# Routing tokens to their two chosen experts in sorted tiles, instead of running all eight experts on every token

## The chip, the cores and the metric

The kernel runs on one core of one Trainium2 chip. The metric is the device time of one execution, in microseconds. TensorE is called PE here, VectorE DVE, ScalarE ACT, GpSimd POOL, and SyncE (which only issues transfers) SP.

## What is computed

The input is 8 sequences of 256 tokens with 128 features. Each of two layers is an attention part and a mixture of experts, each added to its input. Layer 0 has a gated delta-rule attention (one recurrence per head), then layer 1 has a causal softmax attention of 16 heads followed by its own MLP. Both mixtures have one shared expert and eight routed experts of which each token uses two; `rw` and `gates` are zero for the other six:

```python
# layer 0, hidden width 176
scores = softmax(xf @ gate_w.T); _, idx = top_k(scores + gate_b, 2)
h = silu((einsum('td,edh->teh', xf, w1) + b1) * (einsum('td,edh->teh', xf, w3) + b3))
y = einsum('te,ted->td', rw, einsum('teh,ehd->ted', h, w2) + b2)
# layer 1, hidden width 512
probs = softmax(x @ router_w); top_k_prob, top_k_idx = top_k(probs, 2)
for e in range(8):
    routed_out += gates[..., e:e+1] * (gelu(x @ routed_up[e]) @ routed_down[e])
x = x + shared_out + routed_out
```

## The kernel before, in words

**First part.** A software pipeline over the eight sequences (`for it in range(-2, SEQS)`) computes the delta-rule attention. In iteration `it` each engine works on sequence `i = it`, prepares `n = it + 1` and loads and convolves `f = it + 2`. The order of the work of each engine is written out by hand, and engines wait for each other only through semaphores. The last iteration (`it == SEQS - 1`) has no successors to prepare. On PE it is `solve` (L1286), `outputs` (L1299), `end_state` (L1310), `from_state` (L1323), `turn_heads` (L1344) and `project_out` (L1358); on DVE `gated` (L2005), `take_state`, `query_state`, `residual` (L2020); on POOL `weighted` (L517), `root_of_squares` and `normalise`. Between them stand the first products of the first mixture (`up_tile(0, k)`, L1393).

**Second part.** `pair_layers(it)` runs four turns; a turn is a pair of sequences, 512 tokens in four chunks of 128. The experts are dense: every expert is applied to all 512 tokens, and the gate, zero for six of eight, multiplies its output on DVE. A turn has these stages:

1. Layer 0's mixture, called f: 14 `up_tile` steps of two products of 512 columns (L1393), the products with `w2` (L1572, L1573), and 32 gated additions (L2250).
2. Two norms on two chunks each, twice, then `turn_tokens`, the projection to queries, keys and values (L1622), the rotation (L2275 to L2279), and six stages of scores `scores(u)` on PE (L1658, L1664), each followed by a row maximum on DVE (L2287).
3. The scores again, turned (L1700), exponentials on ACT (L1022), products with the values (L1723), output projection (L1773), a norm, the MLP (L1783, L1788), a norm.
4. Layer 1's mixture, called m: `route`, then nine experts `up` (L1595, four products of 512 columns) and `down` (L1605, sixteen of 128).

In the m mixture, experts 0 to 2 run in their own turn; experts 3 to 8 are put into the next turn's stages, where PE would wait (`SCORE_LATE`, `PROJ_LATE`, `MLP_LATE`). In the first turn those places are filled with idle products (`keep_busy`, L1069), or not at all. In the last turn all nine experts run at the end. `Steps.settle` makes DVE wait for its own earlier instruction where a small one depends on the one before.

## Time and profile before

| | |
|---|---|
| median of 3 runs | 1462.49 us (1462.07 to 1467.66) |
| span of the profiled execution | 1459.5 us, 27412 instructions |
| busy PE, DVE, ACT, POOL | 1289.2 (88%), 917.6 (63%), 691.8 (47%), 313.2 (21%) us |
| moved by DMA | 17.72 MB, 12 GB/s on average |

The profiled execution is one run under the profiler; its span is measured from the first to the last instruction. The profile's page gives busy time by engine, the span in 40 slices, the transfers, and the costliest groups. A PE instruction of f32 data is recorded twice (two passes), so "x32" in a PE row is sixteen products.

### The profile page before, as it was taken

Reading aid. Unit: us, or ns where it says so; the run is one execution under the profiler, and the core shown is the slowest. Engines: PE = TensorE matmul, PEld = TensorE weight load, DVE = VectorE, ACT = ScalarE, POOL = GpSimd, SP = SyncE. Lnnn points to the kernel's source line nnn. Section 1 sums busy time; section 2 is a strip of 40 time slices with the busy share of each in tenths; the row PEclk is TensorE's granted clock in tenths of the full one; section 3 lists DMA queues with packets and bytes.
Section 4 is the critical chain, followed back from the end, with each engine's and each line's share of the span. In section 5 each row is a group of like instructions: output and inputs, shape, how many; then the busy total and the mean of one; then the engine's idle time right before and its main releaser. Section 6 shows DMA issues by size and latency. Waiting matters only on the chain.

```text
span 1459.5 us, 27412 instructions
## 1 busy us (share of the span) xinstructions
PE 1289.2 (88%) x11270; PEld 915.4 (63%) x11270; DVE 917.6 (63%) x2381; ACT 691.8 (47%) x1322; POOL 313.2 (21%) x234
## 2 busy tenths in 40 slices
PE   4778899898989899888987889898998989989898
PEld 3455667676666667676774546765666657666576
DVE  6897989999999999885446234543346323453321
ACT  3656474655557474644421435234453344534442
POOL 4241432625162342624120010000000000000100
PEclk8878889898989999887997899999999999999999
DMA  2100000000000000010400000000000000000000
GB/s 81 52 2 4 2 1 12 2 12 2 12 2 12 2 2 8 2 40 2 159 4 8 1 1 1 8 1 1 8 1 8 1 1 8 1 1 2 1 8 8
DMA packets 15068, 17.72 MB, mean 12 GB/s; under 512 B 2567, under 2 KB 13216, under 8 KB 14560
## 3 DMA queue, kind: packets, MB, share of 16 engines
q1 hardware_dynamic: 12768, 14.09, 2.9%
q8 instruction: 89, 1.46, 0.4%
q0 software_dynamic: 576, 1.76, 0.4%
q10 hardware_dynamic: 1600, 0.12, 0.1%
q14 instruction: 35, 0.29, 0.1%
HBM read 13.87 MB, written 2.10 MB: 11 GB/s over the span
## 4 chain that ended last, share of the span: by engine, by line
PE 56%; DVE 30%; ACT 6%; issue 4%; POOL 3%; DMA 1%; ACTq 0%; DVEq 0%; POOLq 0%
PE ps L1595 8%; PE ps L1605 8%; PE ps L1393 6%; DVE arena L1874 5%; DVE arena L1972 4%; DVE arena L1975 4%; ACT arena L1022 3%; PE ps L1286 2%; DVE arena L2250 2%; PE ps L1228 2%; PE ps L1299 2%; PE ps L1147 2%; PE ps L1664 2%; PE ps L1700 2%; DVE arena L1945 2%
## 5 line engine op out<-in xcount | busy, mean ns | idle before, releaser
L984 ACT ACTIVATE arena<-ps 128x512 f32<-128x512 f32 x144 | 85.2, 597 | 179.1 <-PE ps L1595 179.1
L1874 DVE SCALAR_TENSOR_TENSOR arena<-ps,conv_w,arena 128x255 f32<-128x255 f32 (+2 forms) x384 | 162.5, 475 | 9.5 <-ACT arena L686 4.9
L543 POOL TENSOR_TENSOR rstd<-var_eps,half_power 128x2 f32<-128x2 f32 (+1 forms) x28 | 23.3, 833 | 606.1 <-DVE var_eps L1845 606.1
L1605 PEld LDWEIGHTS ps<-arena 128*128 128x128 f32 x1152 | 132.6, 192 | 24.8 <-issue 9.9
L1605 PE MATMUL ps<-arena 128*128 128x128 f32 x1152 | 136.9, 277 | 7.1 <-ACT arena L984 4.1
L1595 PE MATMUL ps<-arena 128*128 128x512 f32 x288 | 132.7, 606 | 0.0
L2221 DVE SCALAR_TENSOR_TENSOR arena<-ps,gates,arena 128x128 f32<-128x128 f32 x128 | 36.0, 345 | 114.7 <-PE ps L1605 114.1
L537 POOL TENSOR_SCALAR arena<-arena 32x1024 f32<-32x1024 f32 x32 | 88.5, 2765 | 52.8 <-DVE arena L1986 50.7
L1972 DVE TENSOR_TENSOR arena<-arena 128x30 f32<-128x30 f32 (+14 forms) x240 | 94.8, 395 | 7.3
L2287 DVE TENSOR_REDUCE arena<-ps 128x8 f32<-128x2048 f32 (+1 forms) x24 | 54.8, 2292 | 63.3 <-PE ps L1664 63.3
L1975 DVE TENSOR_TENSOR arena<-arena 128x30 f32<-128x30 f32 (+14 forms) x240 | 83.9, 349 | 8.2
L524 POOL TENSOR_TENSOR o_rstd<-ssq,half_power 128x16 f32<-128x16 f32 x16 | 47.0, 2939 | 193.9 <-DVE ssq L2013 193.9
L1130 PE MATMUL ps<-arena 128*128 128x256 f32 x256 | 80.2, 448 | 9.4 <-DVE arena L1874 8.0
L1595 PEld LDWEIGHTS ps<-arena 128*128 128x128 f32 x288 | 50.9, 192 | 59.9 <-issue 44.2
L665 ACT ACTIVATE arena<-ps,log_beta 128x128 f32<-128x128 f32 x256 | 72.8, 368 | 26.5 <-PE ps L1147 26.2
L2100 DVE SCALAR_TENSOR_TENSOR arena<-ps,b,arena 128x512 f32<-128x512 f32 x56 | 41.5, 749 | 64.4 <-ACT arena L817 64.3
L508 POOL TENSOR_TENSOR arena<-con,log_decay 128x512 f32<-128x512 f32 x64 | 65.4, 1040 | 36.8 <-PE ps L1147 23.0
L1286 PE MATMUL ps<-arena 128*128 128x64 f32 x512 | 66.2, 290 | 5.8 <-DVE arena L1947 5.6
L1286 PEld LDWEIGHTS ps<-arena 128*128 128x128 f32 x512 | 64.7, 206 | 10.1 <-issue 8.5
L1147 PE MATMUL ps<-arena,con 128*128 128x512 f32 x128 | 69.9, 629 | 0.0
L1022 ACT ACTIVATE arena<-ps 128x512 f32<-128x512 f32 x96 | 49.5, 602 | 36.6 <-PE ps L1700 36.6
L686 ACT ACTIVATE arena<-ps,conv_w 128x256 f32<-128x256 f32 x128 | 51.6, 486 | 29.7 <-PE ps L1130 29.1
(250 smaller groups left out, 2857.2 us busy)
## 6 DMA issues: line engine op xcount, KB each, us to landing
arena<-in_routed_up SPq DMA_DIRECT2D x1, 2048.0 KB, 9.3
arena<-in_routed_down SPq DMA_DIRECT2D x1, 2048.0 KB, 12.9
x_ln<-in_x SPq DMA_DIRECT2D x8, 128.0 KB, 2.2
arena<-in_w_mix SPq DMA_DIRECT2D x1, 1024.0 KB, 7.3
x_in<-in_x SPq DMA_DIRECT2D x8, 128.0 KB, 2.6
out_x<-x_res SPq DMA_DIRECT2D x8, 128.0 KB, 1.9
arena<-out_x SPq DMA_DIRECT2D x4, 256.0 KB, 3.1
out_x<-arena SPq DMA_DIRECT2D x4, 256.0 KB, 2.2
```

The lines of the kernel that those rows point to most:

```text
L537: pool.tensor_scalar(um[r, :, r], uc[r, :, :], -1.0, None, ALU.mult).then_inc(s["um_blocks"], 1)
L984: act.activation(hid1[half][:, i, :], ps[:, banks[i], :], ACT.Gelu).then_inc(s["mgelu"], 1)
L1022: act.activation(probsT[u % 2][:, j, :], ps[:, 4 + j, :], ACT.Exp).then_inc(s["probs_ready"], 1)
L1130: mm = pe.matmul(ps[:, PAIR_BANK[p], j * SEQ:(j + 1) * SEQ], w_mix[:, m * P:(m + 1) * P], hT3[:, f % 3, :], start=True, stop=True)
L1147: pe.matmul(ps[:, k % 2, :], beyond, gm[k % NB], start=False, stop=True, skip_group_check=True)\
L1286: mm = pe.matmul(ps[:, 5 + g, h * DH:(h + 1) * DH], um[:, VH * c + v, :], v_tok[:, c, v, :], start=True, stop=True)
L1393: mm = pe.matmul(ps[:, up_bank(p, k) + j, :], w[:, i * P:(i + 1) * P], hT0[:, :], start=True, stop=True)
L1595: pe.matmul(ps[:, banks[i], :], m_up[:, e, i * P:(i + 1) * P], hT_m, start=True, stop=True)\
L1605: mm = pe.matmul(ps[:, bank, c * P:(c + 1) * P], hid1[half][:, i, c * P:(c + 1) * P], m_down[:, e, i, :], start=(i == 0), stop=(i == HT1 - 1))
L1874: ins = dve.scalar_tensor_tensor(conv_tile(f, m)[:, sh:SEQ], ps[:, PAIR_BANK[p], j * SEQ:(j + 1) * SEQ - sh], conv_w[:, m, TAPS - 1 - sh:T ...
L1972: me.did(dve.tensor_tensor(tmp, inv[:, j + 1:BLOCK, j:j + 1].to_broadcast([P, rows, j]), inv[:, j:j + 1, 0:j].to_broadcast([P, rows, j]), ...
L1975: me.did(dve.tensor_tensor(inv[:, j + 1:BLOCK, 0:j], inv[:, j + 1:BLOCK, 0:j], tmp, ALU.subtract))
```

## The change

Both mixtures are computed only for the two chosen experts of each token. Tokens are copied to an ordered list in memory, so that all (token, expert) entries of one expert stand together, padded to tiles of 128 entries. A tile belongs to one expert, and its weights are gathered from a table in memory by row number. The number of tiles is fixed: 2 per chunk of 128 tokens and 7 for padding, whatever the routing. The work is in seven groups:

```python
GROUPS = (("f", (0,)), ("f", (1,)), ("f", (2, 3)), ("m", (0,)), ("m", (1,)), ("m", (2,)), ("m", (3,)))
```

with 15, 15, 23, 15, 15, 15 and 15 tiles, 113 in all. For a group, DVE computes from the routing the place of each entry (`places`: 15 small instructions until `slots_ready`, 26 in all). POOL then issues two indirect writes per chunk (`scatter`), one indirect read of weights per tile (`weights`, 708 or 1024 floats on each of 128 partitions, into a ring of 5 buffers), and at the end two indirect reads per chunk (`fetch`). That is 64 + 113 + 64 = 241 indirect transfers. SP loads blocks of four tiles and stores the results. The tables (about 7 MB) and the zeroed lists are written by 28 transfers of SP during the iteration `it == 0`. The shared experts remain dense.

The core of the diff: PE's steps of a tile, then POOL's transfers, then POOL's order after the first part and at the end of a turn. `LAG` is 2 for f and 1 for m, `W_RING` is 5, and in a turn `g` is 2, 3, 4 or 5.

```diff
+            def turn_tile(g, k):
...
+                pe.wait_ge(s[f"xs{b % XS_RING}"], 16 * (b // XS_RING + 1))
+                after(pe, "xT_ready", j)
+                pe.transpose(ps[:, tile_banks(g, j)[1], 0:P], xs[:, b % XS_RING, k % 4, :], ident)\
+                    .then_inc(s["T_psum"], 1)
...
+            def up_tile(g, k):
...
+                pe.wait_ge(s["xT_ready"], j + 1)
+                pe.wait_ge(s[f"w{j % W_RING}"], 16 * (j // W_RING + 1))
+                after(pe, "hid_ready", j - 1)
+                at_w = (F_W1, F_W3, F_RA, F_RB) if GROUPS[g][0] == "f" else range(0, HT1 * P, P)
+                for i, a in enumerate(at_w):
+                    mm = pe.matmul(ps[:, bank, i * P:(i + 1) * P], w[:, a:a + P], xT[:, j % XT_RING, :], start=True, stop=True)
...
+                lag = LAG[GROUPS[g][0]]
+                for k in range(lo, hi):
...
+                    up_tile(g, k)
+                    if k + 2 < TILES[g]:
+                        turn_tile(g, k + 2)
+                    if k >= lag:
+                        down_tile(g, k - lag)
...
+            def scatter(g, lo, hi):
...
+                pool.wait_ge(s["slots_ready"], g + 1)
...
+                    for slots in (slot_high, slot_low):
+                        pool.indirect_dma_start(
+                            out=sent[g], out_offset=bass.IndirectOffsetOnAxis(ap=slots[:, col:col + 1], axis=0),
+                            in_=src, in_offset=None, bounds_check=P * TILES[g] - 1, oob_is_err=False)\
+                            .then_inc(s[f"sent{g % 2}"], 16)
...
+            def weights(g, lo, hi):
...
+                    after(pool, "down_psum", j - W_RING + 1)
+                    pool.indirect_dma_start(
+                        out=w_ring[:, j % W_RING, 0:width], out_offset=None, in_=table,
+                        in_offset=bass.IndirectOffsetOnAxis(ap=row_of[:, j:j + 1], axis=0),
...
+            weights(0, W_RING, 10)
+            inverse_root("f", 2)
+            scatter(1, 0, CHUNKS[1])
+            weights(0, 10, 11)
+            inverse_root("f", 3)
+            weights(0, 11, TILES[0])
+            weights(1, 0, W_RING)
+            fetch(0)
...
+            weights(1, W_RING, 8)
+            for k, _ in A_NORMS:
+                inverse_root(k, 0)
+            weights(1, 8, TILES[1])
+            scatter(2, 0, CHUNKS[2])
+            weights(2, 0, W_RING)
+            fetch(1)
...
+                inverse_root("n6", i)
+                weights(g, in_proj, TILES[g])
+                if i > 0:
+                    fetch(g)
+                scatter(3 + i, 0, G)
+                weights(3 + i, 0, W_RING)
+                if i == 0:
+                    fetch(g)
```

The tiles of group g = 2, 3, 4, 5 run in turn 0, 1, 2, 3: `SLOTS` puts 17 (turn 0) or 11 (turns 1 to 3) tiles into the six stages of scores, three or two into "proj" and as many into "mlp". Group 0 runs partly in the last iteration of the first part (tiles 0 to 4), the rest of it and group 1 after it. Group 6 runs at the end.

**POOL, last iteration of the first part.** Rows of the kernel before: `weighted` (L517), then the two roots and normalisations (L524, L529).

```order
L537 TENSOR_SCALAR arena<-arena 32x32x32 x2
L517 TENSOR_TENSOR arena<-arena,ends 128x256 x4
L524 TENSOR_TENSOR o_rstd<-ssq,half_power 128x16
L529 TENSOR_TENSOR arena<-arena,o_rstd 128x1024
L524 TENSOR_TENSOR o_rstd<-ssq,half_power 128x16
L529 TENSOR_TENSOR arena<-arena,o_rstd 128x1024
```

The same place in the changed kernel: L699 is `scatter`, L660 `weighted`, L711 `weights`.

```order
L699 DMA sent<-h_f,slot_high 1920x128
L699 DMA sent<-h_f,slot_low 1920x128
L660 TENSOR_TENSOR arena<-arena,ends 128x256 x4
...
L711 DMA arena<-table_f,row_of 128x708 x5
L667 TENSOR_TENSOR o_rstd<-ssq,half_power 128x16
L672 TENSOR_TENSOR arena<-arena,o_rstd 128x1024
L667 TENSOR_TENSOR o_rstd<-ssq,half_power 128x16
L672 TENSOR_TENSOR arena<-arena,o_rstd 128x1024
```

Two indirect writes now stand ahead of `weighted`, and eleven transfers (six more L699 where the dots are) ahead of the first root.

**POOL, turns 0 to 1 of the changed kernel** (before, POOL issued no transfer there): scatter of group 3 (L699), weights (L711), fetch of group 2 (L725).

```order
L699 DMA sent3<-arena,slot_high 1920x128
L699 DMA sent3<-arena,slot_low 1920x128
...
L711 DMA arena<-table_m,row_of 128x1024 x5
L725 DMA arena<-made2,slot_high 128x128
L725 DMA arena<-made2,slot_low 128x128
...
L711 DMA arena<-table_m,row_of 128x1024 x10
L686 TENSOR_TENSOR rstd<-var_eps,half_power 128x2 x4
```

There are eight L699 and sixteen L725 in all; the weights of tiles 5 to 14 of group 3 come only after the sixteen.

**PE, scores of turn 1.** Before: L1658 and L1664 are `scores(u)`, L1595 `up` and L1605 `down` of one dense expert.

```order
L1658 MATMUL ps<-causal_bf,ident_bf 128x512 x4
L1664 MATMUL ps<-arena 128x128 x16
L1595 MATMUL ps<-arena 128x512 x4
L1658 MATMUL ps<-causal_bf,ident_bf 128x2x128 x4
L1664 MATMUL ps<-arena 128x256 x8
L1605 MATMUL ps<-arena 128x128 x16
L1658 MATMUL ps<-causal_bf,ident_bf 128x2x128 x4
```

In the changed kernel L1931 and L1937 are `scores(u)`, L1680 `turn_tile`, L1693 `up_tile`, L1704 `down_tile`.

```order
L1931 MATMUL ps<-causal_bf,ident_bf 128x2x128 x4
L1937 MATMUL ps<-arena 128x256 x8
L1693 MATMUL ps<-arena 128x128 x4
L1680 MATMUL ps<-con,arena 128x128
L1704 MATMUL ps<-arena 128x128 x4
L1693 MATMUL ps<-arena 128x128 x4
L1680 MATMUL ps<-con,arena 128x128
L1704 MATMUL ps<-arena 128x128 x4
L1931 MATMUL ps<-causal_bf,ident_bf 128x2x128 x4
```

Where half an expert stood, two tiles stand. The turned scores have no expert work between them any more.

## Rows read from the trace of the kernel before

**Rows 1.** Windows by stage: start:end, us, busy by engine, clock, DMA share, GB/s
```profile
701.20:744.30 43.10, 40.44 (x273) 29.97 (x272) 21.67 (x47) 19.12 (x26) 13.51 (x10) 1.00 0.35 135
744.30:776.80 32.50, 24.72 (x184) 20.36 (x182) 16.76 (x71) 2.52 (x3) 2.78 (x4) 0.97 0.05 13
776.80:860.60 83.80, 70.46 (x606) 42.63 (x607) 31.41 (x64) 28.69 (x52) 5.78 (x5) 0.85 0.00 1
860.60:1038.80 178.20, 164.06 (x1161) 111.39 (x1162) 75.81 (x234) 73.21 (x119) 9.59 (x10) 0.97 0.01 2
...
1216.10:1392.50 176.40, 161.51 (x1163) 110.14 (x1162) 75.70 (x234) 73.77 (x119) 9.60 (x10) 0.99 0.01 2
1392.50:1459.50 67.00, 63.30 (x362) 45.88 (x361) 12.55 (x52) 23.08 (x39) 0.00 (x0) 1.00 0.03 9
```

**Rows 2.** Timeline of PE, turn 1: start, us, instructions (f32 counted twice)
```profile
872.58 3.60 PE L1595 MATMUL ps<-arena 128*128 128x512 f32 x8
876.02 3.73 PE L1605 MATMUL ps<-arena 128*128 128x128 f32 x32
879.59 0.60 PE L1367 MATMUL ps<-con,h_tok 128*128 128x128 f32 x4
```

**Rows 3.** Timeline of POOL, setup: two transfers, one small power
```profile
4.43 0.70 POOL L494 TENSOR_TENSOR rstd<-var_eps,half_power 128x2 f32<-128x2 f32 x1 [3.47 <-DVE var_eps L1845]
...
35.11 0.81 POOL L480 DMA_DIRECT2D w<-in_w  x1
...
41.75 0.54 POOL L488 DMA_DIRECT2D w2r<-in_w2r  x1
```

**Rows 4.** Page, DMA issues: KB each, us to landing
```profile
arena<-out_x SPq DMA_DIRECT2D x4, 256.0 KB, 3.1
out_x<-arena SPq DMA_DIRECT2D x4, 256.0 KB, 2.2
w<-in_w POOLq DMA_DIRECT2D x1, 896.0 KB, 4.9
...
w2r<-in_w2r POOLq DMA_DIRECT2D x2, 96.0 KB, 2.6
```

**Rows 5.** Timeline of DVE: ends of a route chain, of a two-chunk norm, and a maximum
```profile
796.76 2.29 DVE L2287 TENSOR_REDUCE arena<-ps 128x16 f32<-128x2048 f32 x1 [1.84 <-PE ps L1664]
...
924.54 0.49 DVE L1838 BATCH_NORM_STATS2 stats<-arena 128x6 f32<-128x128 f32 x2
...
926.32 0.60 DVE L1851 TENSOR_SCALAR h_tok<-arena,mv,rstd 128x128 f32<-128x128 f32 x2 [0.81 <-POOL rstd L543]
...
1039.00 0.19 DVE L2054 TENSOR_REDUCE rmax<-ps 128x4 f32<-128x32 f32 x1 [1.05 <-PE ps L1545]
...
1042.33 0.19 DVE L2092 TENSOR_TENSOR gates<-score,is 128x32 f32<-128x32 f32 x1
```

**Rows 6.** Timeline, last iteration of the first part
```profile
703.94 1.18 POOL L517 TENSOR_TENSOR arena<-arena,ends 128x256 f32<-128x256 f32 x2 [19.79 <-ACT arena L775]
...
708.37 1.09 PE L1310 MATMUL ps<-arena 128*64 128x128 f32 x16
...
708.48 0.69 DVE L2005 SCALAR_TENSOR_TENSOR arena<-ps,arena 128x512 f32<-128x512 f32 x1 [1.02 <-PE ps L1299]
```

**Rows 7.** Windows: scores of turn 0 without experts, of turn 1 with them
```profile
786.00:804.00 18.00, 16.99 (x161) 10.31 (x160) 12.54 (x6) 1.57 (x4) 0.00 (x0) 0.66 0.00 1
946.50:977.80 31.30, 28.88 (x243) 18.07 (x241) 13.82 (x7) 8.46 (x15) 0.00 (x0) 1.00 0.00 1
```

**Rows 8.** Timeline of ACT, turn 0: a copy of 128 columns
```profile
778.50 0.28 ACT L1000 ACTIVATE arena<-ps 128x128 f32<-128x128 f32 x1 [1.74 <-PE ps L1622]
```

**Rows 9.** Timelines of POOL and DVE, turn 1: the same four DVE instructions twice
```profile
1014.56 1.27 POOL L602 TENSOR_TENSOR arena<-arena 128x512 f32<-128x512 f32 x1
...
1014.62 3.14 DVE L1851 TENSOR_SCALAR h_tok<-arena,mv,rstd 128x128 f32<-128x128 f32 x4 [1.12 <-POOL rstd L543]
...
1032.29 1.12 DVE L1851 TENSOR_SCALAR h_tok<-arena,mv,rstd 128x128 f32<-128x128 f32 x4 [1.13 <-POOL rstd L543]
```

More of the change, by code:

```diff
@@ L621, in _ @@
+            for i in range(PAIRS):
+                turn(i)
+            weights(LAST_GROUP, W_RING, TILES[LAST_GROUP])
+            fetch(LAST_GROUP)
         @block.scalar
@@ new lines, in hidden_of_tile @@
+            def hidden_of_tile(g, k):
+                j = TILE0[g] + k
+                h = hid[:, j % HID_RING, :]
+                if GROUPS[g][0] == "f":
+                    act.wait_ge(s["prod_done"], j + 1)
+                    act.activation(h[:, 0:2 * P], h[:, 0:2 * P], ACT.Silu).then_inc(s["hid_ready"], 1)
+                else:
+                    act.wait_ge(s["up_psum"], j + 1)
+                    after(act, "down_psum", j - HID_RING + 1)
+                    act.activation(h, ps[:, tile_banks(g, j)[0], :], ACT.Gelu).then_inc(s["hid_ready"], 1)
@@ new lines, in _, with load_table @@
+            tiles(0, 6, 11)
+            turned_f(2)
+            tiles(0, 11, TILES[0])
+            turned_f(3)
+            tiles(1, 0, 2)
+            router(2)
+            tiles(1, 2, TILES[1])
+            for h in range(2):
+                gate_shared(2, h, 6 + h)
+            for h in range(2):
+                hidden_shared(2, h)
+            tables = [2]
+            def load_table(function):
+                act.wait_ge(s["act_step"], tables[0])
+                act.activation(act_pad[:, :], act_pad[:, :], function, scale=0.0).then_inc(s["act_step"], 1)
+                tables[0] += 1
@@ L1044, in pair_layers @@
[L1044 to L1056 removed]
+                slot("proj")
+                turned(i, 2, 3)
@@ new lines, in turn @@
+                for k in range(HT1):
+                    act.wait_ge(s["fup_psum"], i * (HT1 + 1) + k + 1)
+                    act.activation(hid1[:, k, :], ps[:, k, :], ACT.Gelu, bias=a_b1[:, k:k + 1]).then_inc(s["fgelu"], 1)
+                slot("mlp")
+                turned(i, 3, 3)
+                router(3 + i)
+            act.wait_ge(s["w_c_in"], 16 * 12)
+            for i in range(PAIRS):
+                turn(i)
+            hidden_m(PAIRS - 1)
+            tiles(LAST_GROUP, 0, TILES[LAST_GROUP])
@@ L1475, in _ @@
                 if it == SEQS - 1:
-                    up_tile(0, 9)
+                    tiles(0, 2, 5)
                 if has_i:
@@ L1816, in _ @@
+                mm.then_inc(s["fup_psum"], 1)
+                slot("mlp")
+                turn_tokens(i, 3, 3, tokens_m(i), "n6")
+                route_m(i)
+            for i in range(PAIRS):
+                turn(i)
+            up_m(PAIRS - 1)
+            counts(LAST_GROUP)
+            down_m(PAIRS - 1)
+            pe.wait_ge(s["shared_added"], PAIRS)
+            tiles(LAST_GROUP, 0, TILES[LAST_GROUP])
         @block.vector
@@ L2092, in route @@
[L2092 to L2102 removed]
+                weights = rw[:, at_x:to_x, 0:E] if kind == "f" else gates[:, at_x:to_x, :]
@@ new lines, in turn @@
+                if i >= 2:
+                    dve.wait_ge(s[f"sent{(1 + i) % 2}"], 16 * SENT[1 + i])
+                norm(me, "n6", i, x, tokens_m(i))
+                slot("mlp")
+                dve.wait_ge(s["h_ready"], NORM_NO["n6", i])
+                me.did(dve.tensor_tensor(x, x, tokens_m(i), ALU.add))
+                me.settle()
+                route(me, 3 + i)
+            for i in range(PAIRS):
+                turn(i)
+            places(me, LAST_GROUP)
+            add_shared(PAIRS - 1)
```

1626 lines of the change are left out of this document (939 added, 687 removed), and 4 rows, old and new, of the table SLOTS.

## The prediction

> **What bounds the kernel now.** I read the windows by stage first. PE is busy 40.44 of 43.10 us in the last iteration of the first part and 164.06 of 178.20 in a full turn [rows 1]. The three full turns cover 860.6 to 1392.5, and the last takes 176.40; the dense mixture left for the end adds 67.00. In a full turn DVE and ACT are busy 75.81 and 73.21 us, POOL 9.59 [rows 1]. So turns are bound by PE, and most of that is expert work: four products of 512 columns take 3.60 us (0.90 each), sixteen of 128 take 3.73 (0.233 each), four transposes 0.60 (0.15 each) [rows 2]. A dense f mixture is 28 products of 512 and 76 of 128, 42.9 us; an m expert is 7.33 us, nine are 66. Four turns: 435 us.
>
> Turn 0 has no m experts inside: from its projection to the end of its router it takes 83.80 us [rows 1]. That is the attention's own chain, and what a turn comes down to if experts cost nothing.
>
> **What the change removes and adds.** An f tile is six products and a transpose, 1.55 us on PE; an m tile eight and one, 2.01. With 53 f and 60 m tiles (203 us) and the dense shared experts (4 x 6.4 and 4 x 7.3), PE has 258 us of expert work instead of 435. If PE alone decided, 177 us would go. It does not: tiles hang on POOL, which issues 241 indirect transfers in order.
>
> **The unknown price: one indirect issue on POOL.** No row shows one. From below, a plain issue takes 0.54 us; from above, the widest plain issue with one small arithmetic pass over 128 row numbers, 0.81 + 0.70 = 1.5 [rows 3]. I take 1.1, nearer the middle since a row number per partition must be read, but no power taken. Landing takes 2.2 to 3.1 us for 128 to 256 KB, 2.6 for 96 KB from POOL and 4.9 for 896 KB [rows 4]; I take 2.5 after the issue for every indirect transfer.
>
> **Pace of a tile.** DVE's copy and two products of an f tile are near 0.28 us each by the same width in the norm, 1.12/4 [rows 9]; ACT's four pieces are 0.28 us or a little more [rows 8]. `up_tile(k)` waits for the Silu of tile k-2, which ACT runs behind the gates of k-1; that adds about 0.4, so an f tile takes 1.9 when nothing else is late. An m tile stays on PE: 2.0. Cover gone, these would be 3 us and more (rival 3).
>
> **The sum, stage by stage**, against the span of 1459.5.
>
> *Up to 744.3.* The tables are written by SP under the DVE-bound first part: nothing. In the last iteration two indirect writes stand ahead of `weighted`, which began at 703.94 [rows 6]. They wait for `slots_ready`: `gated` ended at 709.2 [rows 6], PE's new fillers ahead of `outputs` move it 2.2 us, 15 small DVE instructions at 0.21 (17 took 3.5 us, an ACT wait in them [rows 5]) make 714.6, two issues 716.8, `weighted` 719.2. `end_state` had run at 708.37 [rows 6]: 10.8 us late. Everything of the second chunk is behind it: the state, `from_state`, `solve`, `outputs`. Then `places(1)` with 26 instructions stands ahead of `gated` on DVE (5.5), and the first two tiles ahead of `turn_heads` on PE (4.7). The later tiles replace `up_tile` steps of like length. Sum: +21, 765.5 instead of 744.3.
>
> *Then to turn 0.* Before, 32.5 us [rows 1]. Now, in the order in which POOL forces it: store and reload of the last pair 6, norm of pair 2 3.5; eight writes and a weight 9.9, landing 2.5; tile 10 and the norm of pair 3 5.5; a weight and its landing 3.6; four tiles 7.6; drain and store 4.5; eight fetches 8.8, the padding memsets 1.6, a weight 3.6; tile 5 of group 1 2; `places(2)` 6.5; combine 2.3; two norms of 2.4 [rows 5] 4.9; two tiles 3.8; two norms 4.9; a weight 3.6; seven tiles and drain 15.3; shared expert 8; turn 1.5. That is 110: turn 0's projection starts at 875.5 instead of 776.8. The whole f mixture of pairs 0 and 1 is then done.
>
> *Turn 0:* the 83.8, plus the shared expert of pair 3 between projection and scores (10), plus 17 f tiles in the scores. A slot is 1.8 for the scores, 2.3 for the maximum, which DVE does ahead of the products (2.29 us [rows 5]), then the last tile's chain, 8 us in all; five slots, a short one of 6 and 2.1 of scores make 48 against 18 [rows 7], +30. Six tiles in the two other places +6. 130: 1005.5.
>
> *Turns 1 to 3:* 83.8; shared expert and counts 8.7; rotations behind `places` 2.7; scores as in turn 1 before, 31.30 with 18.3 us of experts in them [rows 7], now 22 of tiles: 35.0, plus 2.5 in which the first tile is awaited (eight writes, a block loaded), against 18, +19.5; next transpose 1.4, small change in the last two places 1. 117 each. In turn 1 the sixteen fetches of group 2 stand ahead of tile 5's weights: 17.6 us, of which the slots cover 10.6: +7. 358 in all: 1363.5.
>
> *End:* last store and fetch of group 5 10.6; eight writes 8.8, block loaded 4.6 (with PE idle), copies 0.5; fifteen tiles 30, drain 1.9; store 2.6; eight fetches 8.8 and landing 2; combine 1.2; output 2.6. 74 against 67.00 [rows 1]: 1437.5.
>
> *Clock.* Scores of turn 0 without experts ran at a granted 0.66, those with experts at 1.00 [rows 7]. So idle stretches make the tiles in them slower. About 30 tiles between 744 and 876 follow stalls; at the lower of the two levels an f tile is some 2.8 us instead of 1.9. If a third of them meet it, +9.
>
> **1446.5 span, and with the 3.0 us by which the median stands over this execution, 1450 us.** The gain is 12.5 us (0.9%), out of 177 taken from PE.
>
> **A collision that speaks against it.** Four DVE instructions of one kind took 3.14 us while POOL's 1.27 us addition ran beside them, and 1.12 us when it did not [rows 9]: 2.0 us lost to 1.27 us of POOL's work, so either engine can hold the other up. In the new order DVE copies 113 transposed tiles and more products beside POOL's issues. If each of the 90 issues below had to wait out one such DVE instruction of 0.28 us, the sum would grow by 25 us and end at 1475; that is the lower part of rival 2. Before, no transfer of POOL was issued beside such work, so no row shows it for an issue. The Trainium skill (SBUF — State Buffer, "SBUF: two separate sides") states this for transfers: while DVE runs an f32 copy or tensor_scalar in its two-port mode, POOL cannot write the descriptors of a transfer, and the transfer seems blocked. By that rule, the trace's collision on an addition would be met on an issue too.
>
> **Rivals.**
> 1. *Cheap issue.* Some 90 issues lie on the path: 2 in the last iteration, 20 before turn 0, 27 in turns 1 to 3 and 16 fetches in turn 1, 25 at the end. At 0.54 us the sum falls 50: **1400**. For: plain issues [rows 3]. Against: 128 row numbers to be read.
> 2. *POOL is the bound (the slower side).* At 1.5 to 2.0 us, through its own work or held up by DVE's copies as above, 90 issues add 36 to 81: **1486 to 1531**. It decides from 1.24 us an issue, where the sum meets 1462.5. For: the collision of rows 9, power at 0.70 [rows 3]. Place: `scatter` and `fetch` ahead of `weights`.
> 3. *Chains do not overlap.* If each of the 113 tiles waits once for its own copy, activation and transfer, 0.6 us more each: **+68, 1518**. Against: two transposes ahead, lag of 2 and 1.
> 4. *Transfer bound.* 512 KB per tile at 896 KB in 4.9 us is 2.8 us a tile [rows 4]; only the last 15 run at 2.0, +12: **1462**, no change.
> 5. *PE decides after all:* stalls overlap, 1459.5 - 177 plus the turns' cover: below 1380. Against: turn 0 shows 83.8 with nothing inside.
>
> That tiles are not fewer than dense work cannot be: their number is fixed.
>
> **How the numbers follow.** Mine (issue 0.9 to 1.24) 0.38; rival 1 0.17; rival 2 0.23; rival 3 0.09; rival 4 0.08; rival 5 0.05. About 0.5%, 7 us, is what a measurement of this kernel can tell from no change. Faster: 0.17 + 0.05 + 0.31 of mine; same 0.11; slower 0.36. Range: from rival 1 with stages better packed, 1388, to rival 2 at its middle, 1510; the likeliest alone is 1430 to 1463.
>
> **What would show it.** An indirect issue in POOL's timeline at 1.1 us; `end_state` some 11 us later; turn 0's projection near 875; turns near 117 us with PE idle ahead of the first tile; the end near 74. Wrong if an issue costs much less or more, if POOL is busy without a gap through the turns, if a slot of two tiles takes over 6 us, or if the clock falls in the turns.

## The result, and the profile after

The changed kernel takes 1536.8 us (median of 4 runs, 1526.6 to 1547.3) against 1463.7 for the kernel before on the same chip: 1.049 times as long, 95% interval 1.044 to 1.055. The prediction was 1450, with a range of 1388 to 1510: it has the wrong sign, and its range misses the time by 27 us. The profiled execution took 1540.2 us, its span is 1538.1.

The page of the changed kernel, busy time by engine and, in 40 slices, the clock that was granted to PE, in tenths of full speed (9 is 90% or more); before, PE was busy for 1289.2 us (88%):

```profile
PE 1190.9 (77%) x10951; PEld 908.1 (59%) x10983; DVE 916.8 (60%) x2516; ACT 668.3 (43%) x1450; POOL 540.9 (35%) x465
...
PEclk9778898999989998975967699788778897989967
```

PE lost 98 us of busy time, not 177, since much of what is left ran at half clock. The change also drops 54 idle products, 12.1 us, that the kernel before ran just ahead of turn 0 and in it (`keep_busy`); neither the 177 nor the forecast counts them, and no run shows what their absence costs. The stages answer to [rows 1] (last iteration from the same instant; to turn 0's projection; turns 0 to 3, each to the end of its router; the end). Columns as there:

```profile
701.20:782.40 81.20, 59.91 (x376) 49.77 (x377) 31.50 (x97) 19.42 (x41) 29.16 (x25) 0.79 0.24 74
782.40:906.10 123.70, 69.08 (x388) 60.76 (x386) 46.56 (x192) 36.67 (x109) 57.16 (x59) 0.72 0.36 106
906.10:1054.50 148.40, 112.06 (x905) 85.18 (x908) 61.35 (x180) 61.34 (x151) 38.58 (x40) 0.87 0.28 82
1054.50:1194.80 140.30, 109.81 (x878) 80.41 (x879) 52.99 (x175) 46.34 (x90) 44.26 (x45) 0.79 0.26 82
1194.80:1324.50 129.70, 104.75 (x877) 76.69 (x879) 50.76 (x167) 46.32 (x90) 36.08 (x37) 0.84 0.27 85
1324.50:1447.90 123.40, 97.69 (x877) 72.72 (x879) 45.00 (x135) 46.32 (x90) 33.26 (x33) 0.90 0.29 91
1447.90:1538.10 90.20, 42.37 (x303) 38.68 (x302) 16.45 (x76) 17.25 (x37) 39.07 (x39) 0.77 0.42 135
```

| stage | before | forecast | measured |
|---|---|---|---|
| to the last output projection | 744.3 | 765.5 | 782.4 |
| to turn 0's projection | 32.5 | 110 | 123.7 |
| turn 0 | 83.8 | 130 | 148.4 |
| turns 1 to 3 | 531.9 | 358 | 393.4 |
| end | 67.0 | 74 | 90.2 |
| span | 1459.5 | 1437.5, and 9 for the clock | 1538.1 |

Every stage is longer than forecast. The clock was 0.97 to 1.00 in the full turns before [rows 1] and is 0.79 to 0.90 now. Turns 2 and 3 have the same PE work and almost the same idle time (25.0 and 25.7 us, the length less PE's busy time), and differ by 6.3 us at 0.84 and 0.90.

**POOL's issues.** Timeline of POOL in turn 2 (start, length, instruction, idle before it); the median of 53 f weights is 0.997 us, of 60 m weights 0.992:

```profile
1207.76 1.01 POOL L699 DMA_INDIRECT sent<-arena,slot_high  x1 [1.52 <-DVE slot_low L2428]
1209.08 1.00 POOL L699 DMA_INDIRECT sent<-arena,slot_low  x1 [0.30 <-issue]
...
1216.83 0.98 POOL L699 DMA_INDIRECT sent<-arena,slot_low  x1 [0.30 <-issue]
1218.12 1.04 POOL L711 DMA_INDIRECT arena<-table_m,row_of  x1 [0.30 <-issue]
```

An issue is 1.0 us, but 0.3 us pass before the next: the pitch of the queue, which is what a series costs, is 1.31 us (the mean of 161 pairs in series; medians 1.29 for writes, 1.31 for reads). The transfers, from issue to landing (median us):

```profile
arena<-sent SPq DMA_DIRECT2D x23, 256.0 KB, 4.9
...
arena<-table_m,row_of POOLq DMA_INDIRECT x60, 5.6
arena<-table_f,row_of POOLq DMA_INDIRECT x53, 4.0
...
arena<-made,slot_high POOLq DMA_INDIRECT x32, 2.5
```

**The last iteration.** PE's last `solve` in the kernel before and in the changed one, then `end_state` and tile 5 of group 0 in the changed one:

```profile
701.18 3.68 PE L1286 MATMUL ps<-arena 128*128 128x64 f32 x32
...
698.60 6.93 PE L1537 MATMUL ps<-arena 128*128 128x64 f32 x32
...
723.47 1.98 PE L1561 MATMUL ps<-arena 128*64 128x128 f32 x16 [9.34 <-POOL arena L660]
...
773.59 2.05 PE L1693 MATMUL ps<-arena 128*128 128x128 f32 x8 [3.37 <-issue]
```

`end_state` waits for `weighted` (L660), which POOL starts at 721.0, behind two writes whose slots were ready at 718.5, where 714.6 was forecast.

**The first tile.** PE in turn 2: scores of stage 0, then the first sorted block; the last row is the first product of a tile:

```profile
1214.89 1.17 PE L1937 MATMUL ps<-arena 8*128 8x128 f32 x32
1224.18 0.45 PE L1680 MATMUL ps<-con,arena 128*128 128x128 f32 x1 [8.12 <-DMA arena<-sent]
...
1225.34 1.94 PE L1693 MATMUL ps<-arena 128*128 128x128 f32 x8
```

Slots ready, eight writes, a landing and a block load come one after the other. PE waits 8.1 us, and the four products behind the wait take 1.94 us instead of 1.06: half clock (the granted clock from 1219.9 to 1239.9, shown further down, is 0.67).

**Later blocks.** SP's queue at the end (L524 loads a block of four tiles, L531 stores one):

```profile
1488.75 0.36 SPq L531 DMA_DIRECT2D made<-arena  x1
1489.15 0.51 SPq L524 DMA_DIRECT2D arena<-sent  x1
1501.97 0.36 SPq L531 DMA_DIRECT2D made<-arena  x1
1502.38 0.51 SPq L524 DMA_DIRECT2D arena<-sent  x1
```

PE's first look at those two blocks, and the products behind the first wait:

```profile
1494.98 0.33 PE L1680 MATMUL ps<-con,arena 128*128 128x128 f32 x1 [3.07 <-DMA arena<-sent]
...
1496.21 1.92 PE L1693 MATMUL ps<-arena 128*128 128x128 f32 x8
...
1507.28 0.33 PE L1680 MATMUL ps<-con,arena 128*128 128x128 f32 x1 [2.86 <-DMA arena<-sent]
```

The first two blocks were loaded together at 1471.1. Each third or later block is issued 0.4 us behind the start of a store, and that store waits until four finished tiles are there. The buffer for the block had long been free.

### The profile page after: what moved, and what is told of

It reads as the page before. It is cut to its first block, busy times and chain, and to the rows that moved or that the text cites. A ratio compares the mean times of both kernels' runs of the same rounds, so it can differ in the third digit from the quotient of the medians.

```text
span 1538.1 us, 28311 instructions
## 1 busy us (share of the span) xinstructions
PE 1190.9 (77%) x10951; PEld 908.1 (59%) x10983; DVE 916.8 (60%) x2516; ACT 668.3 (43%) x1450; POOL 540.9 (35%) x465
## 4 chain that ended last, share of the span: by engine, by line
PE 43%; DVE 28%; issue 13%; ACT 8%; DMA 6%; POOL 2%; SPq 0%; POOLq 0%; ACTq 0%; DVEq 0%
PE ps L1693 7%; DVE arena L2162 5%; DMA arena<-sent 5%; DVE arena L2260 4%; PE ps L1704 4%; DVE arena L2263 4%; PE ps L1975 2%; ACT arena L1261 2%; PE ps L1398 2%; PE ps L1479 2%; PE ps L1537 2%; PE ps L2071 2%; PE ps L1995 2%; DVE arena L2233 2%; PE ps L1381 1%
## 5 line engine op out<-in xcount | busy, mean ns | idle before, releaser
L1693 PE MATMUL ps<-arena 128*128 128x128 f32 x904 | 149.6, 318 | 46.9 <-issue 25.0
L1693 PEld LDWEIGHTS ps<-arena 128*128 128x128 f32 x904 | 134.0, 227 | 59.9 <-issue 54.4
L2472 DVE COPY arena<-ps 128x128 f32<-128x128 f32 x113 | 32.6, 288 | 179.2 <-PE ps L1680 165.5
L1680 PE MATMUL ps<-con,arena 128*128 128x128 f32 x113 | 38.0, 336 | 101.7 <-DMA arena<-sent 57.3
L1704 PE MATMUL ps<-arena 128*128 128x128 f32 x692 | 108.6, 299 | 5.7 <-ACT arena L1068 5.7
L686 POOL TENSOR_TENSOR rstd<-var_eps,half_power 128x2 f32<-128x2 f32 (+1 forms) x28 | 24.9, 891 | 228.2 <-DVE var_eps L2120 228.1
L1061 ACT ACTIVATE arena<-ps 128x512 f32<-128x512 f32 x60 | 35.8, 597 | 155.8 <-PE ps L1693 155.8
L1704 PEld LDWEIGHTS ps<-arena 128*128 128x128 f32 x692 | 98.0, 214 | 7.3 <-ACT arena L1057 4.8
L711 POOL DMA_INDIRECT arena<-table_m,row_of x60 | 59.9, 998 | 100.0 <-PE ps L1704 91.4
L2263 DVE TENSOR_TENSOR arena<-arena 128x30 f32<-128x30 f32 (+14 forms) x240 | 83.8, 349 | 8.3
L711 POOL DMA_INDIRECT arena<-table_f,row_of x53 | 53.6, 1011 | 95.2 <-PE ps L1704 87.4
L1680 PEld LDWEIGHTS ps<-con,arena 128*128 128x128 f32 x113 | 18.9, 167 | 108.0 <-issue 72.6
L1047 ACT ACTIVATE arena<-ps,arena 128x128 f32<-128x128 f32 x53 | 19.4, 367 | 125.1 <-PE ps L1693 125.1
## 6 DMA issues: line engine op xcount, KB each, us to landing
table_m<-in_routed_up SPq DMA_DIRECT2D x1, 2048.0 KB, 13.4
```

Source lines behind the costliest of these rows:

```text
L711: pool.indirect_dma_start(out=w_ring[:, j % W_RING, 0:width], out_offset=None, in_=table, in_offset=bass.IndirectOffsetOnAxis(ap=row_of[:, ...
L1680: pe.transpose(ps[:, tile_banks(g, j)[1], 0:P], xs[:, b % XS_RING, k % 4, :], ident)\
L1693: mm = pe.matmul(ps[:, bank, i * P:(i + 1) * P], w[:, a:a + P], xT[:, j % XT_RING, :], start=True, stop=True)
L1704: mm = pe.matmul(ps[:, tile_banks(g, j)[2], 0:P], hid[:, j % HID_RING, i * P:(i + 1) * P], w[:, a:a + P], start=(i == 0), stop=(i == len(a ...
L2263: me.did(dve.tensor_tensor(inv[:, j + 1:BLOCK, 0:j], inv[:, j + 1:BLOCK, 0:j], tmp, ALU.subtract))
```

## The experiments

Thirteen variants ran. All times are medians; the kernel before stayed at 1463 to 1464 us beside them.

**Loads ahead of stores.** SP's order alone:

```diff
-                    if k >= 1:
-                        store_block(g, k - 1)
-                store_block(g, BLOCKS[g] - 1)
+                    if k >= XS_RING:
+                        store_block(g, k - XS_RING)
+                for k in range(BLOCKS[g] - XS_RING, BLOCKS[g]):
+                    store_block(g, k)
```

(and for group 0: stores 0 and 1, loads of blocks 0 and 1 of group 1, store 2, load of block 2, store 3.) 

> Only SP's order changes: each block of sorted rows is loaded ahead of the store of the block three before it, not behind the store of the block two before it, and the first blocks of group 1 ahead of the last stores of group 0. Theory A (the later blocks come late because a load stands in SP's queue behind a store that waits for finished tiles): PE's waits for a block other than a group's first vanish (2.9 us, 2.4, 2.1 in turn 0; 1.1; 1.1 and 1.3; 1.1 and 0.8; 3.1 and 2.9 at the end; 5.7, 3.1 and 3.0 before turn 0), 28 us together, and with them tiles that run at half clock: 1537 falls to about 1500. Theory B (the indirect issues of POOL pace the tiles anyway, so that weights are late where blocks were): less than 10 us, above 1525.

Measured: 1496.5 us, 40 less (ratio to before 1.023, 1.018 to 1.029). Turns 0 to 3 and the end:

```profile
904.60:1037.10 132.50, 102.76 (x909) 77.21 (x910) 61.28 (x180) 61.01 (x151) 39.81 (x40) 0.95 0.31 92
1037.10:1170.10 133.00, 102.56 (x879) 76.43 (x879) 53.02 (x175) 46.34 (x90) 44.37 (x45) 0.86 0.27 87
1170.10:1289.70 119.60, 96.33 (x878) 72.15 (x878) 50.79 (x167) 46.33 (x90) 36.13 (x37) 0.91 0.29 93
1289.70:1409.30 119.60, 96.33 (x879) 72.19 (x878) 45.00 (x135) 46.40 (x90) 33.31 (x33) 0.91 0.30 94
1409.30:1493.00 83.70, 41.05 (x301) 37.22 (x300) 16.46 (x76) 17.07 (x37) 39.11 (x39) 0.76 0.46 145
```

Turn 0 came from 148.4 to 132.5, where 130 had been forecast, and turns 2 and 3 to 119.6 against 117. Before turn 0 nothing came back: its projection starts at 904.6 instead of 906.1, although block waits of 11.8 us went; weights are waited for there instead. (The waits that the expectation lists make 31 us, not 28.) Theory A holds, and the order of one queue is the largest single cause.

Most of the gain is not waiting. From turn 0 to the end PE's idle time, the length of a stage less PE's busy time, fell by 16 us, and its busy time, for the same number of products, by 28: the products ran at a higher clock once the waits were gone. Not all of the 28 belongs to the edit. Turn 2 has the same code in the changed kernel and in the run with the last iteration edited (below), and PE is busy for 104.8 us in one trace and 96.5 in the other. Turn 0 is firm: in the four traces with the old order of SP it is idle for 36.0 to 37.4 us and busy for 109.0 to 117.9, in the ten with loads first idle for 28.9 to 30.5 and busy for 101.3 to 107.7.

**Tiles later in the scores.** In turns 1 to 3:

```diff
-    {"u0": (0, 1), "u1": (1, 3), "u2": (3, 5), "u3": (5, 7), "u4": (7, 9), "u5": (9, 11), ...
+    {"u2": (0, 2), "u3": (2, 5), "u4": (5, 8), "u5": (8, 11), ...
```

> In turns 1 to 3 the eleven tiles of the scores stand in stages 2 to 5 (2, 3, 3, 3) instead of in all six (1, 2, 2, 2, 2, 2); turn 0 and the rest as before. Theory A (the spreading puts the first tile ahead of what POOL and SP have ready, 8 us of waiting in stage 0): the wait is covered by the scores and maxima of stages 0 and 1, some 5 to 6 us a turn, so 15 to 18 us less, about 1520. Theory B (what is saved there comes back, since tiles no longer hide a maximum and the scores alone run at half clock): within 5 us of 1537.

Measured: 1543.8 us (1.055, 1.049 to 1.062), 7 above, which is within the spread of the two sets of runs, so no gain: theory B. With loads first as well:

> The order of SP of loads first, and the tiles of turns 1 to 3 in score stages 2 to 5. Theory A (the first wait of 8 us is covered by the scores of stages 0 and 1, which was lost to the late blocks before): some 4 us a turn, 12 us below 1496.5, about 1484. Theory B (tiles that don't stand between two maxima leave PE idle there, and the half clock stays): no gain, within 4 us of 1496.5. If both are at work, between.

Measured: 1505.2 us (1.027, 1.021 to 1.032); turns 2 and 3 take 122.7 and 122.4 us instead of 119.6. In turn 2 the clock was 0.51 from stage 1, which has no tile, to the first tile of stage 2 (window 1203.2 to 1211.6), and theory A falls.

**Idle products in front of the waits.**

```diff
+                            keep_busy(4, 32)
                     slot(f"u{u}")
...
+            keep_busy(4, 72)
             tiles(LAST_GROUP, 0, TILES[LAST_GROUP])
```

> Idle products of PE (512 columns, 0.23 us each at full clock, written to a free bank) are put ahead of the two longest kinds of wait: 32 of them ahead of the first tile of turns 1 to 3 (waits of 8 us), 72 ahead of the first tile at the end (a wait of 18.8 us). No useful work is added or moved. Theory A (the lower clock that the records show for some 10 us after each such wait is a price of its own, about 4 us of work each): 3 x 4 + 5 = 15 us less or a little more, about 1520, and the granted clock of the stretches behind the waits at 1.00. Theory B (the waits themselves are the whole price, and what is late behind them is paced by POOL): no change, 1537, whatever the clock shows.

Measured: 1538.8 us (1.049, 1.044 to 1.055), no change. Windows of turn 2 of the changed kernel, from shortly ahead of the first wait:

```profile
1209.90:1219.90 10.00, 4.51 (x56) 3.23 (x55) 6.64 (x15) 3.26 (x6) 7.56 (x9) 0.97 0.15 48
1219.90:1239.90 20.00, 15.25 (x110) 13.02 (x111) 6.14 (x8) 3.22 (x7) 5.52 (x6) 0.67 0.61 199
```

This kernel, the same place and 10 us more:

```profile
1208.10:1218.10 10.00, 8.57 (x75) 5.02 (x74) 6.60 (x15) 3.26 (x6) 7.56 (x9) 1.00 0.17 51
1218.10:1238.10 20.00, 18.83 (x179) 14.77 (x178) 7.40 (x10) 4.09 (x9) 7.44 (x8) 1.00 0.74 238
1238.10:1248.10 10.00, 6.49 (x50) 5.06 (x49) 2.37 (x4) 1.75 (x4) 1.97 (x2) 0.84 0.58 167
```

The clock stayed at 1.00 in place of 0.67, and the tiles were quicker there. Then PE stood at the next block for 3.5 us instead of 1.1. The gain went into a wait. With loads first:

> The order of SP of the run with loads first, and the idle products of the run with fill. In the fill run the clock behind the first wait stayed at 1.00, but the tiles then only reached the next block of rows sooner and waited 3.5 us for it instead of 1.1. Theory A (the low clock costs work, and what it gave back was lost to the late blocks): with blocks in time the fill now pays, 12 to 18 us below the 1496.5 of loads first, about 1481. Theory B (the clock is no price here, the tiles are paced by POOL's weights): within 4 us of 1496.5.

Measured: 1505.2 us (1.029, 1.027 to 1.031), 9 above the run without fill, where 15 less was expected. Turn 2 took 119.0 us, turn 3 and the end 4 us more each: at the end the tiles, quicker at first, waited 0.8 and 2.7 us for weights, and the clock fell behind that wait. Neither theory as written holds. Of the 9 us some 3 stand before turn 0, where nothing differs.

**The last iteration.**

```diff
-                if it == SEQS - 1:
-                    scatter(0, 0, 1)
...
-                    scatter(0, 1, CHUNKS[0])
+                    scatter(0, 0, CHUNKS[0])
...
-            tiles(0, 5, 6)
             turn_heads(SEQS - 1, 1, 1)
             project_out(SEQS - 1, SEQS, 1, False)
-            tiles(0, 6, 11)
+            tiles(0, 5, 11)
```

> Only the last iteration of the first part: the two indirect writes that stood ahead of weighted are issued behind it, and tile 5 of group 0 stands behind the output projection of the last sequence on PE, ACT and DVE, not between its two turns (POOL issues the root for its norm before the weights of tile 8 for that). Theory A (these two places put POOL's queue on the path of the recurrence: end_state 15.1 us late, a wait of 3.4 us for weights and half-clock products behind it): the first part ends 15 to 18 us earlier and the whole is 1520. Theory B (the sorted work of groups 0 and 1 has its own chain of issues on POOL from the same start, so the time is only waited elsewhere): turn 0's projection starts within 5 us of where it did, 1533 to 1537.

Measured: 1523.6 us (1.039, 1.034 to 1.045), 13 less. Turn 0's projection starts at 894.2, 11.9 us earlier, and `end_state` follows 10.5 us behind the start of the last `solve` instead of 24.9 (19.0 to 19.8 in five other traces with the old order here and a faster `solve`). Theory A, a little smaller.

**Half of the fetches.** On top of loads first, with `slot_high` alone in `fetch` and its row used for both experts.

> The order of SP of loads first, and only the row of the higher slot of each token is fetched and used for both experts: 32 of the 241 indirect transfers are left out (the output is another one). It prices POOL's queue, whose issues stand 1.31 us apart. Theory A (an issue costs only where a wait on POOL ends last: 7 us ahead of tile 5 of turn 1 with the half clock behind it, 3.4 us ahead of the scatter at the end, 5.2 us behind the last tile, up to 5 us before turn 0): 20 to 24 us below 1496.5, about 1474. Theory B (POOL's queue is the bound): all 32 count, 42 us, 1455 or below. Theory C (issues are hidden): less than 8 us.

Measured: 1477.6 us (1.010, 1.004 to 1.017): 19 us for 32 issues, 0.6 us each, or about 14 of the 32 at the pitch of 1.31. The runs lie between 1469 and 1489, so the 19 is uncertain by several us. In the trace turn 1 took 120.2 us instead of 133.0 and the end 75.5 instead of 83.7, while turns 2 and 3 took 6 us more together, and nothing changed before turn 0. So an issue costs where it stands ahead of something that is waited for, in turn 1 and at the end. That is theory A, just below its 20 to 24 us.

**POOL's order.** On top of loads first and the last-iteration edit:

```diff
                     normalise(i, 0)
+                if it == SEQS - 1:
+                    scatter(1, 0, CHUNKS[1])
...
+                if i == 1:
+                    fetch(2, 0, 2)
+                    for k in range(5):
+                        weights(g, W_RING + 2 * k, W_RING + 2 * k + 2)
+                        fetch(2, 2 + k, 3 + k if k < 4 else 8)
...
+            fetch(LAST_GROUP - 1, 2, 4)
             weights(LAST_GROUP, W_RING, TILES[LAST_GROUP])
```

> No work is taken away. On top of loads first and the last-iteration edit, POOL's order is changed in three places: the eight writes of group 1 are issued in the gap between the two roots of the last sequence; in turn 1 the sixteen fetches are spread between the weights of tiles 5 to 14; at the end four of the eight fetches of group 5 stand behind the first five weights, and DVE combines them behind the fourth tile's copy. Theory A (the order of the queue, not its total, is what costs): last iteration 13, group 0 and 1 about 12, turn 1 8 to 10, end 5: 38 us below 1496.5, about 1458. Theory B (POOL is the bound, whatever its order): at most 15 us, above 1480.

Measured: 1474.2 us (1.009, 1.006 to 1.011), 22 less instead of 38. Turn 0's projection starts at 879.1 (25.5 earlier, as expected), turn 1 takes 126.0 instead of 133.0, the end 81.7 instead of 83.7. Turns 2 and 3, in which nothing was changed, took 3.8 and 3.4 us more with the same idle time of 23 us, that is, with slower products. The result lies between the two theories: order alone is worth more than theory B allows, and less than theory A adds up. Then the stretch before turn 0:

```diff
-            weights(0, 8, 10)
-            weights(0, 10, 11)
+            weights(0, 8, 13)
             inverse_root("f", 3)
...
-            weights(1, 0, W_RING)
-            fetch(0)
+            weights(1, 0, W_RING + 1)
+            fetch(0, 0, 2)
+            weights(1, W_RING + 1, 8)
+            fetch(0, 2, 4)
...
+            tiles(1, 6, TILES[1])
             dve.wait_ge(s["base_added"], 2)
             combine(me, 0)
```

> On top of the run with POOL's order changed, the stretch between the last iteration and turn 0: the weights of tiles 11 and 12 of group 0 are issued ahead of the root for pair 3's norm, the weights of tiles 5 to 7 of group 1 are issued ahead of or between the eight fetches of group 0, and DVE combines group 0 and makes the four norms behind group 1's last tile instead of between its tiles 6 and 8. In the run before, PE waited there 7.0 us (tile 11), 8.7 (tile 5 of group 1), 9.8 (DVE's copy of tile 8, behind the norms) and 8.2 (weights of tile 8). Theory A (each is a queue's order): the first two go, the last two are replaced by about 12 us of combine and norms after the tiles, partly beside the shared expert: 15 to 20 us less, 1474 becomes about 1457, below the kernel before. Theory B (the sum of POOL's issues in this stretch bounds it): less than 5 us.

Measured: 1451.5 us (0.992, 0.989 to 0.995), 23 less; turn 0's projection starts at 858.9. Theory A. Then the chain ahead of each turn's first tile:

```diff
-                    up_m(i - 1)
                     counts(2 + i)
+                    up_m(i - 1)
...
-                rotate(i, 0)
-                rotate(i, 1)
                 if i > 0:
                     places(me, 2 + i)
+                rotate(i, 0)
+                rotate(i, 1)
```

> On top of the run with the norms last: in turns 1 to 3 and at the end PE's counts stand ahead of the shared expert's first products and DVE's places ahead of the rotations; the fetches of the group before stand behind the writes and the first weights of the new group, spread between its later weights, and DVE combines behind the scores in turns 2 and 3 too. The slots were ready 4 to 5 us after they could be, and the first tile waited 8 to 9 us for the chain of slots, eight writes, block load. Theory A (that chain is what the turn waits for): 4 us in each of turns 1 to 3 and at the end, 16 us, to about 1441. Theory B (rotations and turned queries come later by as much as the first tile comes sooner): no change.

Measured: 1444.0 us (0.985, 0.983 to 0.988), 8 less, half of what was expected; the first waits in turns 1 to 3 are 6.7, 3.9 and 4.4 us. Its profiled execution came to turn 0 only at 870.7, 11.8 us later than the run before in the same code. It was 4.7 us late at the last `solve` already, and that `solve` took 6.93 us instead of 4.54; the granted clock from 700 to 745 was 0.75, where that one had 0.92. What its edit brings is therefore read from the medians and from the turns, which took 122.9, 119.9 and 116.2 us instead of 125.7, 120.2 and 122.1.

**What the spreading gives.** On top of loads first, in turns 1 to 3:

```diff
+    {"u5": (0, 1), "proj": (1, 8), "mlp": (8, 15)},
```

> On top of loads first (1496.5): in turns 1 to 3 only one of the fifteen tiles stands in the scores (in the last stage), seven stand behind the output projection and seven behind the MLP. It asks what the spreading over the scores is worth. Theory A (two tiles in a stage add 2.5 us to a stage that takes 3 us alone, so spreading hides about a third of a tile's 2 us): ten tiles of 2.0 us moved out cost 20 us, against 14 us which they cost in the scores and the first wait of 8 us that vanishes: about 2 us less a turn, 1490. Theory B (the stages of scores hide the tiles): 15 us more a turn, 1540. Scores without tiles at half clock speak for more.

Measured: 1533.7 us (1.049, 1.046 to 1.053), 37 more: theory B. PE in the scores of turn 2 of this kernel, one stage and the start of the next:

```profile
1195.70 1.04 PE L1939 MATMUL ps<-causal_bf,ident_bf 128*128 128x256 bf16 x4 [2.49 <-DVE arena L2684]
1196.67 2.09 PE L1945 MATMUL ps<-arena 8*128 8x256 f32 x16
1201.18 1.03 PE L1939 MATMUL ps<-causal_bf,ident_bf 128*128 128x256 bf16 x4 [2.42 <-DVE arena L2684]
```

A stage takes 5.5 us with nothing in it, as with two tiles: PE waits 2.4 us for the maximum, and its own products run at half clock (the window 1196.0 to 1225.7 shows 0.50). Is it the clock or the stage? Nine idle products behind each of the first five stages:

```diff
+                    if i > 0 and u < UNITS - 1:
...
+                        keep_busy(4, 9)
```

> The not-spread run (1533.7), with nine idle products of 512 columns (2.0 us at full clock) behind each of the first five stages of scores in turns 1 to 3, while DVE takes the maximum (2.3 us). In the not-spread run each stage took 5.5 to 5.9 us at half clock, as long as with two tiles in it at full clock. Theory A (what the tiles in the scores give is above all the full clock, the scores' own products taking 1.7 us instead of 3.1): a stage takes 4.2 us, 5 to 7 us less a turn, 1515 to 1518. Theory B (a stage has that length whatever the clock, by DVE's maximum and the waits): no change, 1533.

Measured: 1513.7 us (1.033, 1.030 to 1.037), 20 less. PE at the same place:

```profile
1189.16 0.61 PE L1939 MATMUL ps<-causal_bf,ident_bf 128*128 128x256 bf16 x4 [0.44 <-DVE arena L2689]
1189.70 1.15 PE L1945 MATMUL ps<-arena 8*128 8x256 f32 x16
1191.00 1.89 PE L1328 MATMUL ps<-causal_bf,ident_bf 128*128 128x512 bf16 x8 [0.16 <-issue]
1193.26 0.61 PE L1939 MATMUL ps<-causal_bf,ident_bf 128*128 128x256 bf16 x4 [0.37 <-DVE arena L2689]
```

A stage is 4.1 us now, its products 1.76 instead of 3.13. So the clock has a price. Idle products gave back 20 of the 37 us that the tiles in the scores had been worth: about half of what spreading gives can be had by holding the clock.

**Fill where nothing else is late.** The run with the counts early, with 16 idle products ahead of the first tile in turns 1 to 3 and 40 at the end.

> The run with the counts early, and idle products of 512 columns ahead of the first tile: 16 in turns 1 to 3 (waits of 6.7, 3.9 and 4.4 us there), 40 at the end (9.9 us). Theory A (a lower clock behind a wait costs work that nothing else then covers): 2 to 3 us a place, 8 to 10 us less than 1444, now that blocks are in time. Theory B (as in the two fill runs before, the clock falls a little later instead, or the weights become the wait): within 4 us of 1444.

Measured: 1431.0 us (1430.5 to 1431.3), 0.978 of the kernel before (0.976 to 0.980), 13 less than without: theory A. This version has the changed kernel's arithmetic and transfers in another order, with idle products added, and beats both kernels. Its turns 1 to 3 and end:

```profile
997.50:1114.50 117.00, 100.61 (x893) 73.48 (x895) 53.02 (x175) 46.52 (x90) 44.36 (x45) 0.93 0.32 99
1114.50:1230.60 116.10, 101.39 (x891) 74.65 (x893) 50.92 (x167) 46.38 (x90) 36.18 (x37) 0.91 0.30 95
1230.60:1346.00 115.40, 99.12 (x891) 72.24 (x893) 45.02 (x135) 46.45 (x90) 33.45 (x33) 0.94 0.31 98
1346.00:1429.20 83.20, 51.80 (x341) 41.68 (x341) 16.53 (x76) 17.27 (x37) 38.95 (x39) 0.81 0.46 147
```

Not all 13 are the fill's. The turns took 122.9, 119.9 and 116.2 us without it, so 10 us went there, and the end, with its 40 idle products, took 1.8 us more. Another 9.7 us between the two profiled executions stand before turn 0, where nothing differs and the run without fill had its slow `solve`. So the fill is worth some 9 us, all of it in the turns.

## Why the prediction was wrong

The frame was right: the turns fell from 178 us towards the attention's own chain, turn 0 got longer, and most of PE's gain was lost in waits. The sizes of four terms were not, all to the same side.

1. **Blocks in time: forecast 0, measured 40 us.** The pace of a tile ("1.9 when nothing else is late", 2.0) took every block but a group's first as loaded in time. I saw SP load and store blocks in one queue and did not ask what each load stands behind. This is the step that failed, and with it corrected turn 0 is within 2.5 us of the forecast. The late blocks cost less by the waits themselves (16 us from turn 0 on) than by the clock behind them. The rivals that come nearest in time get no credit for their mechanisms: rival 2 reaches 1531 only at 2.0 us an issue, and rival 3 (1518) has a wait for each tile, while the waits came once a block.
2. **An issue: forecast 1.1 us, measured 1.31.** I took the length of one instruction for the price of one in a series; the 0.3 us between two of them are no part of any row's length. Over the 90 issues of the sum that is 19 us. It lies beyond the 1.24 at which rival 2 was to decide. But by the prediction's sum it makes 1469, a fifth of the miss, and POOL was not the bound: it was busy for 35% of the time, and the two edits of order, without a transfer less, took 45 us off (1496.5 to 1451.5), where leaving out 32 took 19. Rival 1 (0.54 us an issue) is out by the same rows.
3. **The first tile of a turn: forecast 2.5 us of waiting, measured 8.0 to 8.6** in three turns, 17 us; and 18.8 at the end, where eight writes and a block, 13.4, were in the sum. Landing (2.3) and block load (4.9) were near the forecast and the issues 1.7 us longer for eight, but I let the scores cover more of the chain than they can: stage 0 is 2 us of PE.
4. **The clock: forecast 9 us, and only before turn 0.** "If the clock falls in the turns" stood among what would make the forecast wrong, and it fell in every turn. Its price is only partly settled: some 9 us could be had back by idle products in the best version and 20 where the scores stood empty, but nothing while blocks were late; loads first brought up to 28 us of it back in the trace. Terms 1 and 4 overlap by that. The full sum in the changed kernel was not measured by itself.

The last iteration was forecast 21 us longer and became 38. `end_state` began at 723.5, 15.1 us late, not 10.8. A part of that is this trace's own: in five of the fourteen traces with sorted tiles, this one among them, the last `solve` ran at half clock (6.93 us). In the five traces with the same order here and a faster `solve`, `end_state` came 19.0 to 19.8 us behind its start, against 7.2 before: some 12 us late, near the forecast. The larger miss stands behind it: tile 5 waited 3.4 us for weights that POOL issued behind two roots, with half-clock products behind. Undoing both gave 13 us. The forecast of the stretch before turn 0 (110) was 14 short, of which about 20 pitches of 0.21 are 4 us, and the rest is waits for weights, which land in 4.0 us, not 2.5.

These terms don't add up one by one, since an edit often moves a wait to the next late thing. Shown by undoing is: blocks 40, order in the last iteration 13; with the order behind it changed too, turn 0's projection started at 858.9 instead of 904.6, earlier than the 875.5 of the forecast. Pitch and landing are read from the trace, and their share is worked out, not shown.

Rival 4 (bytes) is out: the DMA engines were busy for 24 to 42% of these stages, and the best version moves the same bytes in turns of 115 to 117 us. Rival 5 is out too, with PE idle for about a fifth of each turn.

**The collision of DVE and POOL** [rows 9] was met on issues only in a tenth of the size of the one on an addition. DVE's timeline of the changed kernel, a norm of four chunks beside the writes of group 1, and one at the end with POOL idle:

```profile
786.63 1.30 DVE L2125 TENSOR_SCALAR h_f<-arena,mv,rstd 128x128 f32<-128x128 f32 x4 [2.88 <-POOL rstd L686]
...
1444.24 1.11 DVE L2125 TENSOR_SCALAR arena<-arena,mv,rstd 128x128 f32<-128x128 f32 x4 [1.19 <-POOL rstd L686]
```

POOL at the first of these two places:

```profile
786.80 1.10 POOL L699 DMA_INDIRECT sent<-h_f,slot_high  x1 [0.21 <-issue]
788.20 0.99 POOL L699 DMA_INDIRECT sent<-h_f,slot_low  x1 [0.30 <-issue]
```

Four of DVE's instructions beside an issue took 1.30 us instead of 1.11, and the issue 1.10, as the first of a series does elsewhere too (1.07 at 1196.06, where DVE runs small instructions only). The 113 copies of turned tiles took 0.276 to 0.293 us each. In all four places of this trace where such a norm stood beside an issue, its longest instruction took 0.39 to 0.54 us instead of 0.34. So 0.2 us at most at a time and nothing that can be seen on the queue, against the 25 us of rival 2's lower part. The rule of the Trainium skill (SBUF — State Buffer, "SBUF: two separate sides") is stated there with copies from SBUF to SBUF. The tile copies here read PSUM, so they do not speak against it. The norm's instructions go from SBUF to SBUF; beside them no issue took over 1.13 us, so these runs show no issue held up for long.

## What to carry to other kernels

When work is cut into small pieces fed by queues, write down for every queue what each transfer stands behind and what that waits for: a load behind a store of results is as late as the results. Price a queue by the distance between two starts, not by the length of one. Look for late things in the order in which they hide each other, since a cure ahead of the next late thing shows no gain: idle products gave 0, then a loss of 9, then a gain of some 9 us once blocks and weights came in time. (They were also fewer in the last case, 16 and 40 instead of 32 and 72, and no run separates the two.) Before reading a small difference from two traces, look whether it stands where the edit is.

## What the hardware showed that was not expected

- Indirect transfers from POOL start 1.31 us apart in a series, whether they move 64 KB of rows or gather 512 KB of weights (each instruction 0.97 to 1.15 us).
- A stage of scores without any tile took 5.5 us at a granted 0.50 and 4.1 with idle products at full clock. Filling one wait moved the drop of the clock to the next.
- The same 32 products of the last `solve` took 3.7 to 4.6 us in nine traces and 6.93 in five, in the same code up to there: the level of the clock at one place differs from execution to execution.
- A memory fill of POOL can hold a small DVE instruction up far more than an issue does. DVE's timeline, one instruction of the route beside the fill, and the same on half as many numbers at the end:

```profile
839.64 1.92 DVE L2377 TENSOR_SCALAR room<-room 128x8 f32<-128x8 f32 x1
...
1450.61 0.18 DVE L2377 TENSOR_SCALAR room<-room 128x4 f32<-128x4 f32 x1
```

POOL's fill at that time:

```profile
840.13 1.40 POOL L793 MEMSET arena<- 128x1536 f32 x1
```

DVE's instruction takes 1.92 us instead of 0.18 and ends with the fill. In three more traces the same instruction met the fill and ended with it (0.87, 1.83 and 1.92 us). Copies of turned tiles, which read PSUM, took 0.29 us beside the fill as elsewhere.
